# Issuing the weight-piece transfers from ScalarE instead of SyncE

### What is the reference?

```python
# layer: x = LN(x + attention(x)); x = LN(x + ffn(x))
q, k, v = heads(h @ Wq), heads(h @ Wk), heads(h @ Wv)      # 4 heads, dk 256, dv 512
gk = log_sigmoid(h @ Wgk1 @ Wgk2 + bgk2) / 16
def step(S, inp):                                         # chunked gated linear attention
    b = cumsum(g_c); q_g = q_c * exp(b) * scale; k_intra = k_c * exp(-b)
    o = tril(q_g @ k_intra.T) @ v_c + q_g @ S
    S_new = S * exp(b_last)[..., None] + (k_c * exp(b_last - b)).T @ v_c
o = o * rsqrt(mean(o * o) + 1e-5) * g_norm_w * silu(h @ Wg)
attention = o @ Wo

def fake_quant_weight(w):                                 # per tensor, so the maximum of all of w comes first
    scale = max(abs(w)) / 127
    return clip(round(w / scale), -128, 127) * scale
def qat_lora_linear(x, W, b, A, B):
    return x @ fake_quant_weight(W).T + b + 2 * (x @ A.T) @ B.T
ffn = qat_lora_linear(gelu(qat_lora_linear(x, W_fc, ...)), W_proj, ...)
```

### Which lines change?

`load_piece` and `store_piece` move, unaltered, from SyncE's program to ScalarE's. SyncE issued the store of each piece of step g, and the load of the piece three later, in its step g. ScalarE issues them in its step g + 1, after the Square of that step and ahead of its own scaling of pieces. SyncE keeps the output stores of the attention stage, the loads of Wo, x and the ring, and the DMA transposes.

```diff
 # @block.sync
-            def load_piece(p):
-                if p >= P_END:
-                    return
-                if p >= 3:
-                    sem, val = used(p - 3)
-                    e.wait_ge(s[sem], val)
-                kind, n = KINDS[p]
...
-                e.dma_start(out=dst, in_=src).then_inc(s["ql%d" % (p % 3)], 16)
-
-            def store_piece(p):
-                kind, n = KINDS[p]
-                if kind not in ("wo", "qf", "qp"):
-                    return
...
-                e.wait_ge(s[sem], val)
-                e.dma_start(out=dst, in_=qb[slot]).then_inc(s["qs%d" % slot], 16)
...
             for g in range(NS + 2):
-                if g == 8:
-                    for p in range(3):
-                        load_piece(p)
-                for p in PIECES[g]:
-                    store_piece(p)
-                    load_piece(p + 3)
...
 # @block.scalar: load_piece and store_piece as above, then in its loop over g
                     e.activation(out=junk, in_=O[u % 2][:], func=AF.Square, scale=1.0 / math.sqrt(512.0),
                                  accum_out=col(C_SSQ + u % 4)).then_inc(s["ac_ss"], 1)
+                if g == 8:
+                    for p in range(3):
+                        load_piece(p)
+                for p in PIECES[g - 1] if g else ():
+                    store_piece(p)
+                    load_piece(p + 3)
                 for p in ([p for p in PIECES[g] if KINDS[p][0] in ("wo", "bf", "bp")]
                           + [p for p in PIECES[g + 1] if KINDS[p][0] in ("qf", "qp")]):
                     kind, n = KINDS[p]
...
+            for p in PIECES[NS]:
+                store_piece(p)
             for i in range(4):
                 e.wait_ge(s["so%d" % i], 16 * 32)
```

More of the change, by code:

```diff
@@ L253, in _ @@
                 e.dma_start(out=wgk2[32 * r:32 * r + 16, :], in_=wgk2[0:16, :]).then_inc(s["wg2c"], 16)
-            def load_piece(p):
-                if p >= P_END:
-                    return
-                if p >= 3:
-                    sem, val = used(p - 3)
-                    e.wait_ge(s[sem], val)
-                kind, n = KINDS[p]
[L262 to L272, removed]
-                e.dma_start(out=dst, in_=src).then_inc(s["ql%d" % (p % 3)], 16)
-            def store_piece(p):
-                kind, n = KINDS[p]
-                if kind not in ("wo", "qf", "qp"):
-                    return
-                dst = {"wo": wo_s, "qf": wfc_s, "qp": wpj_s}[kind][:, n * 1024:(n + 1) * 1024]
-                sem, val = used(p)
-                slot, _ = out_slot(p)
-                e.wait_ge(s[sem], val)
-                e.dma_start(out=dst, in_=qb[slot]).then_inc(s["qs%d" % slot], 16)
             def load_og(t, j):
@@ L766, in _, with load_piece, store_piece @@
         def _(e):
+            def load_piece(p):
+                if p >= P_END:
+                    return
+                if p >= 3:
+                    sem, val = used(p - 3)
+                    e.wait_ge(s[sem], val)
+                kind, n = KINDS[p]
+                dst = wst[p % 3]
+                if kind in ("af", "qf"):
+                    src = w["WfcT"][:, n * 1024:(n + 1) * 1024]
+                elif kind in ("ap", "qp"):
+                    src = w["WpjT"][:, n * 1024:(n + 1) * 1024]
+                elif kind == "wo":
+                    src = wov[:, n, :]
+                elif kind == "bf":
+                    dst, src = wst[p % 3][0:16, :], w["BfcT"][:, n * 1024:(n + 1) * 1024]
+                else:
+                    dst, src = wst[p % 3][32:48, :], w["BpjT"][:, :]
+                e.dma_start(out=dst, in_=src).then_inc(s["ql%d" % (p % 3)], 16)
+            def store_piece(p):
+                kind, n = KINDS[p]
+                if kind not in ("wo", "qf", "qp"):
+                    return
+                dst = {"wo": wo_s, "qf": wfc_s, "qp": wpj_s}[kind][:, n * 1024:(n + 1) * 1024]
+                sem, val = used(p)
+                slot, _ = out_slot(p)
+                e.wait_ge(s[sem], val)
+                e.dma_start(out=dst, in_=qb[slot]).then_inc(s["qs%d" % slot], 16)
             def gate_in(q):
```

### What did one profiled run look like?

How to read it: one execution, slowest core, us unless ns; L and a number is a source line. 1 busy time by engine, 2 the same in 40 slices (tenths; PEclk the granted TensorE clock), 3 DMA queues, 4 the chain that set the end, 5 groups by cost and what they waited for, 6 DMA issues and landing times.

```text
span 2089.1 us, 32083 instructions; the slowest of 8 cores (2077.1 to 2089.1 us)
## 1 busy us (share of the span) xinstructions
PE 2006.5 (96%) x9776; PEld 903.6 (43%) x9776; DVE 875.7 (42%) x1435; ACT 768.2 (37%) x1267; POOL 536.7 (26%) x739
## 2 busy tenths in 40 slices
PE   5999999999999999998899999999999999999998
PEld 2444444444444444443344444444444444444443
DVE  3566677776777666665302032112220322122202
ACT  3576655556666656641130402203003022030130
POOL 3332223322232223231820050040230500403300
PEclk9999999999999999999999999999999999999999
DMA  9946463445555355489606337055063370551531
GB/s 155 178 144 181 127 162 112 119 118 167 155 168 159 109 129 141 133 202 230 200 26 176 101 88 208 8 151 152 31 176 97 89 213 1 152 151 34 178 108 65
DMA packets 186675, 276.50 MB, mean 132 GB/s; under 512 B 111392, under 2 KB 128032, under 8 KB 183008
## 3 DMA queue, kind: packets, MB, share of 16 engines
q1 hardware_dynamic: 182608, 253.04, 43.2%
q0 software_dynamic: 3904, 21.40, 6.4%
HBM read 215.83 MB, written 54.53 MB: 129 GB/s over the span
## 4 chain that ended last, share of the span: by engine, by line
PE 85%; ACT 4%; DMA 4%; issue 3%; DVE 2%; SPq 2%; POOL 0%; DVEq 0%; ACTq 0%; POOLq 0%
PE r L755 21%; PE r L536 10%; PE r L621 9%; PE r L700 8%; PE r L596 8%; PE o L723 7%; PE r L723 7%; PE pt L723 3%; PE psc L723 3%; PE r L670 2%; PE o L649 2%; DMA mem<-mem 1%; SPq L287 1%; ACT L817 1%; PE o L654 1%
## 5 line engine op out<-in xcount | busy, mean ns | idle before, releaser
L860 ACT ACTIVATE mem<-r,cols 128x512 bf16<-128x512 f32 x256 | 198.9, 777 | 798.3 <-PE r L755 798.3
L755 PE MATMUL r<-mem,wts 128*128 128x512 bf16 x2048 | 443.5, 379 | 0.6 <-ACT mem L860 0.6
L755 PEld LDWEIGHTS r<-mem,wts 128*128 128x128 bf16 x2048 | 200.3, 98 | 242.4 <-issue 1.0
L621 PE MATMUL r<-wts,mem 128*128 128x512 bf16 x1024 | 244.5, 382 | 9.5 <-ACT mem L817 6.7
L471 POOL TENSOR_SCALAR lnc<-lnc 128x1 f32<-128x1 f32 x64 | 31.5, 493 | 843.0 <-DVE lnc L1012 744.8
L596 PE MATMUL r<-wts,mem 128*128 128x512 bf16 x1024 | 243.6, 381 | 0.0
L536 PE MATMUL r<-mem,wts 128*128 128x512 bf16 x1024 | 236.7, 385 | 5.1 <-DVE mem L885 3.1
L700 PE MATMUL r<-wts,mem 128*128 128x512 bf16 x1024 | 224.5, 382 | 8.3 <-DVE mem L1031 8.3
L1031 DVE TENSOR_TENSOR mem<-r,mem 128x512 f32<-128x512 f32 x64 | 44.1, 691 | 377.8 <-PE r L700 377.8
L723 PE MATMUL r<-mem 128*128 128x512 bf16 x640 | 190.8, 379 | 0.8 <-DVE mem L1049 0.8
L723 PE MATMUL o<-mem 128*128 128x512 bf16 x640 | 190.6, 379 | 0.6 <-DVE mem L1049 0.6
(11 more groups left out here) (95 smaller groups left out, 2153.6 us busy)
## 6 DMA issues: line engine op xcount, KB each, us to landing
mem<-wpj_s SPq DMA_DIRECT2D x120, 512.0 KB, 4.2
mem<-WfcT SPq DMA_DIRECT2D x64, 512.0 KB, 4.6
mem<-WpjT SPq DMA_DIRECT2D x64, 512.0 KB, 5.3
og_s<-mem SPq DMA_DIRECT2D x128, 128.0 KB, 4.3
mem<-xin SPq DMA_DIRECT2D x32, 512.0 KB, 6.9
y<-mem SPq DMA_DIRECT2D x31, 512.0 KB, 5.8
mem<-Wo SPq DMA_DIRECT2D x16, 512.0 KB, 4.7
wfc_s<-mem SPq DMA_DIRECT2D x32, 256.0 KB, 3.3
```

The source lines that it names most:

```text
L621: mm = e.matmul(out=R[1][:], lhsT=x0[:, k * 512 + c * 128:k * 512 + (c + 1) * 128], rhs=wg[:, h * 4096 + k * 512:h * 4096 + (k + 1) * 512] ...
L755: mm = e.matmul(out=R[o % 2][:], lhsT=wfc[:, o * 1024 + k * 128:o * 1024 + (k + 1) * 128], rhs=x1T[:, k * 512:(k + 1) * 512], start=(k == ...
L860: e.activation(out=h1[:, o * 512:(o + 1) * 512], in_=R[o % 2][:], func=AF.Gelu, scale=col(C_SF), bias=col(C_BFC + o)).then_inc(s["ac_h"], 1)
```

### What were the times without the change?

| | before |
|---|---|
| time, median of 3 runs | 2091.72 us (2086.88 to 2095.26) |
| profiled execution, its own time | 2090.69 us |
| its span, slowest core | 2089.1 us |
| TensorE matmul busy | 2006.5 us (96%) |
| VectorE busy | 875.7 us (42%) |
| ScalarE busy | 768.2 us (37%) |
| GpSimd busy | 536.7 us (26%) |
| chain that ended last | PE 85%, ACT 4%, DMA 4%, issue 3%, DVE 2% |

### Faster or slower?

Run time went up by 1.8%.

The changed kernel took 2130.99 us (median); the ratio to before is 1.0177, 95% interval 1.0129 to 1.0224: slower by 1.8%, clear of the noise. The profiled execution took 2129.24 us. First the page of the changed kernel: the span, busy time by engine, and the DMA issues (count, KB each, median us to landing), which answer to the earlier trace rows.

The account below looks back on a forecast made before the run. TensorE was taken to bound the attention stage (busy 143.17 of 150 us). Five groups at 7 us and two partial ones of about 2.5 us gave 40 us over 2091 us; forecast 2132 us, range 2106 to 2158.

Parts of the forecast that it names:

- The mechanism: Attention stage, steps 61 to about 88: ScalarE scales a piece whose load it just issued, waits 5.3 us, delaying TensorE.
- five groups of four steps at 7 us: From step 61: two plain steps losing 3.8 and 2.2 us, the q/k step about 1 us, per group.
- two partial ones: Incomplete groups of steps between step 61 and about step 88, put at about 2.5 us each.
- waits of 5.3 us: ScalarE before scaling a just-loaded piece: store's issue 0.32, load's issue 0.38 and landing 4.6 us.
- only 1.5 are hidden: Ahead of the state matmul: an earlier 3.14 us wait idled TensorE 1.60 us, so about 1.5 us is hidden.
- steps that prepare a single piece: Later attention steps: loads have about one step of lead, so nothing was added for them.
- The way to the other side: Waits use up only ScalarE's and VectorE's idle time, SyncE stores outputs earlier; time stays 2091 us; within 0.5%: chance 0.10.

### Why was the prediction right, and where its sum was off?

**The main cause.** The change made the kernel slower, 2131 us after 2092, because the transfers go out one step later, not because another engine issues them. With all transfers on ScalarE, but issued at about the old moments from step 61 on, the ratio to before was 1.0018; with the loads on SyncE, but held to the new moment, it was 1.0163, against 1.0177 for the change. So the lateness of the loads by itself makes nearly all of the loss, and the engine, with the moments about as before, nearly none. In the changed kernel ScalarE issued a load, and the next thing in its own program was to scale that piece: from 450 to 700 us (core 3) it waited 67.1 us in 16 waits for such loads, against 13.8 us in 6 before, and TensorE waited behind it.

**The mechanism was the one forecast.** The prediction named the pieces whose load ScalarE would issue in the step in which it scales them (two in plain steps and one in a q/k step, of each four), the way of the wait through merge and state matmul to TensorE, and steps 61 to about 88 as the place. The traces put 28.8 us (median of the cores) between steps 61 and 96. They also put it where it was said: in one group of four steps on core 3 the lag behind the kernel before grew by 1.26 us at step 72 and 4.09 at step 73, the q/k step, and by nothing in the two steps behind it.

**The time, forecast at 2132 us, came out right with two terms off, so its closeness is in part luck.** The sum gave steps 61 to 90 40 us, as five groups of four steps at 7 us and two partial ones; they lost 28.0 us, and 28.8 to step 96. The term that was mis-sized is the group: its 7 us came from waits of 5.3 us of which only 1.5 are hidden. The two waits measured in the group above were 4.22 and 4.66 us, and left TensorE idle 1.42 and 2.14 us before the state matmul: about 2.5 to 2.8 us is hidden. The wait is shorter too, since ScalarE's queue issues ahead of its engine: the load went out at 568.55 us while the Square ran from 568.46 to 569.05. By the medians of the cores the five full groups lost 3.6 to 4.4 us each. Part of that is not waiting but TensorE at a lower clock behind its idle time, which the sum did not have: 8.7 of the 32.8 us that steps 61 to 96 grew on core 7. What the sum left out made up for most of the difference: the last eight steps lost 8.7 us, where the prediction added nothing for steps that prepare a single piece.

**The stores were left out, and they count.** The sum has no term for them. With only the stores issued late from ScalarE the ratio was 1.0080, with 6.4 us lost between steps 61 and 96 and 8.2 behind them. A late store holds one of the two output buffers, and the merge of the second piece after it waits. In the last eight steps of the attention stage, the changed kernel on core 3:

```profile
946.94 0.33 ACTq L759 DMA_DIRECT2D wpj_s<-mem  x1
...
954.80 1.28 DVE L933 SCALAR_TENSOR_TENSOR mem<-mem,r 128x512 bf16<-128x512 f32 x2 [5.20 <-DMA wpj_s<-mem]
```

The store issued at 946.94 landed at 954.64, 7.7 us later, where the median of these stores is 2.3; the merge went only at 954.80, 5.20 us after VectorE was free. A load of Wo (issued at 944.88) and a transpose (945.73) were under way beside it; that they slowed the store is not shown. Such waits stood there before as well: from 910 to 1003 us core 3 had 16.6 us in 6 of them before, and 22.1 us in 8 changed. Late loads from ScalarE, with the stores as before, lost 8.6 us in those eight steps, and the same loads as late from SyncE 2.3, so what makes the loss there is open.

**SyncE, free of pieces, gave little back.** The way to the other side was that waits would use up idle time only, and outputs would leave sooner. Outputs did land sooner (2.5 us from issue instead of 4.3), but no wait of an engine on core 3 hung on them, before or after. What came back is 2.8 us between steps 23 and 61 by the median, with cores from 9.6 us gained to 5.4 lost. One place shows a gain; the kernel before, core 3:

```profile
372.79 0.34 SPq L273 DMA_DIRECT2D mem<-WpjT  x1
...
373.22 0.56 SPq L321 DMA_DIRECT2D cols<-row  x1
...
376.61 0.15 DVE L914 TENSOR_SCALAR cols<-cols 128x1 f32<-128x1 f32 x1 [3.90 <-DMA cols<-row]
```

SyncE issued the small transfer of the weights' scale behind the load of a piece, which itself waits for a reduce, and VectorE stood 3.90 us. Changed, this wait is gone, and core 3 gained 3.99 us in that step (though it is the core that lost 5.4 over the stretch).

**The engine itself.** In the changed kernel the loads of pieces had a queue of their own (ScalarE's), and still landed in 4.8 and 4.1 us, not far from 4.6 and 5.3. The Trainium skill, "DMA: Bandwidth & Descriptors", section "Issuing engines are not separate DMA queues", says that transfers of all issuing engines share the same 16 DMA engines and that issuing from several saves only the sequencer's time. The landing times agree, and so does the ratio of 1.0018 with all transfers on ScalarE and the moments about as before from step 61 on.

### What carries over to other kernels?

Before moving a transfer to another engine, write down two moments for each: when it goes out, and when the first instruction needs it. In an in-order program a load placed just ahead of its own use costs nearly its whole landing, less the slack between that engine and the bottleneck; measure that slack (1.5 us at one place before, 2.5 to 2.8 at two in the changed kernel) before you count on it or against it. A later release also travels: stores hold output buffers, and an issue moved earlier can bring in the wait that guards it. With every load issued early from ScalarE, also before step 61, the loads stood ahead of its Silu and waited for VectorE's reduces: 99.3 us in 28 waits from 100 to 450 us on core 0, and 36 us lost by step 61.

### What did the runs show of the hardware?

A wait cost TensorE more than its idle time. On core 7 from step 61 to 96, before:

```profile
473.58:737.54 263.96, 252.04 (x1440) 113.28 (x1437) 189.42 (x318) 169.88 (x292) 69.29 (x141) 0.99 0.55 155
```

and after:

```profile
472.25:769.04 296.79, 260.72 (x1440) 115.32 (x1437) 189.65 (x318) 169.81 (x292) 69.24 (x141) 0.97 0.44 133
```

The columns are the stretch and its length, then busy time and count of PE, PEld, DVE, ACT and POOL, the granted clock of TensorE, the DMA share and GB/s. The same 1440 matmuls were busy 8.7 us longer, of the 32.8 us that this stretch grew, at a granted clock of 0.97 instead of 0.99. It shows in single places. Three stretches of 4 us in the changed kernel on core 3:

```profile
570.00:574.00 4.00, 3.99 (x28) 1.71 (x26) 2.73 (x4) 0.19 (x1) 1.49 (x3) 1.00 0.74 270
574.00:578.00 4.00, 1.71 (x5) 0.64 (x6) 2.70 (x6) 2.59 (x5) 1.04 (x3) 0.79 0.68 210
578.00:582.00 4.00, 4.00 (x16) 1.67 (x15) 1.53 (x3) 2.73 (x3) 0.93 (x2) 0.78 0.29 118
```

The stretch with the idle time (1.71 us busy) is at 0.79, and the next one is fully busy and still at 0.78: part of it ran at the lower level of 1.2 GHz and the rest at 2.4. The 16 q/k matmuls at step 73 took 3.61 us in the kernel before and 5.30 us with only the stores issued late from ScalarE, where TensorE had stood idle 1.92 us just ahead, both on core 7; the kernel before has:

```profile
560.05 3.61 PE L536 MATMUL r<-mem,wts 128*128 128x512 bf16 x16
```

The Trainium skill, "TensorE: Matmul & The Clock Gate", Part 1, describes these two clocks and that the engine's own busyness picks between them; these stretches agree. With all transfers on ScalarE, but early from step 61 on, the granted clock of this stretch on core 7 was 1.00, and the same matmuls were busy 250.37 us:

```profile
468.83:726.69 257.86, 250.37 (x1440) 112.81 (x1437) 189.07 (x319) 171.71 (x292) 69.25 (x141) 1.00 0.52 157
```
